# A recurrent layer with a routed expert layer: in steps with a tile, seven projection products behind the transposes of h, and the tile's product last

## The chip, the cores and the metric

The kernel runs on one core of a Trainium2 chip. The metric is the device time of one execution in microseconds (us), lower is better.

## The reference

Two layers and a residual. The first is a recurrence over T = 64 steps on N = 128 sequences of width D = 256. The second sends each of the 8192 tokens to one of E = 8 experts and adds the weighted result to the token's input.

```python
xW = jnp.einsum('ntd,dh->nth', x, Wx) + b
def step(prev_h, xw_t):
    next_h = jnp.tanh(prev_h @ Wh + xw_t)
    return (next_h, next_h)
_, hs = jax.lax.scan(step, h0, jnp.swapaxes(xW, 0, 1))
...
logits = jnp.einsum('bsd,ed->bse', h, router_w) + router_b
weights = jnp.max(softmax(logits)); top1 = argmax
y = (h @ expert_w[top1].T + expert_b[top1]) * weights
out = x + y
```

## The kernel before

The work is written as one loop over steps t on every engine, each with its own hand-written order. Steps 0 to 63 are the steps of the recurrence; the loop runs on to step 94 for the tiles that are left.

**The recurrence.** All products are in float32r with operands split into a high and a low part, three products in place of one. The accumulator of step t is `acc[t % 3]`, [128 sequences, 264 columns] in PSUM: 256 of h and 8 router logits of the step before. TensorE fills it in four pieces. `project_begin` and `project_end` add the bias and x times Wx: four products, and three (one with the last low weight, two with the low part of x). `recur_high` adds the high part of h, `hh`, times both parts of Wh and of the router weights (four products), `recur_low` the low part, `hl` (two products), and signals `pre_ready`. ScalarE then does `tanh` into `rows`, and signals `h_ready`; TensorE transposes h in two halves (`turn_h`, into `hTp`); ScalarE casts each half into `hh`, VectorE subtracts and gets `hl`. That is the chain that goes round once a step.

**The tiles.** After every few steps the tokens so far are sorted by expert. VectorE picks each token's expert (`choose`), TensorE counts ranks with small products (`rank`), VectorE makes the slots (`place`), and GpSimd scatters the rows into DRAM, `sorted_rows`. A table of full tiles of 128 rows of one expert is made on VectorE in parts and through one small product on TensorE (`table`). SyncE loads the tiles (`ring`), four steps ahead of use or more. Each step from 22 on, without 27 and 28, has one tile q: TensorE transposes tile q+1 (`turn`, into `tTp`), ScalarE casts it (`hs_hi`), VectorE makes its low part (`hs_lo`), and TensorE multiplies tile q with the expert's matrix (`product`: seven products into `py`, with register operations between them that find the matrix). VectorE finishes it (`tile_out`), and GpSimd scatters the result into `out`. 40 steps of the recurrence have a tile; 31 tiles are left for the steps after.

**The order on TensorE in a step t of the recurrence before the change**: `turn_h(t)`, `project_end(t+2)`, a table's product if due, `recur_high(t+1)`, `turn(q+1)`, `product(q)`, `recur_low(t+1)`, `project_begin(t+3)`, and `rank` if due (every fourth step, t divisible by four). Every engine takes its instructions in that written order; nothing is rescheduled. Every eighth step or so TensorE's sequencer also reads the table of the next round from memory (`entries`), between `turn` and `product`.

**Buffers that matter.** `hTp` and `tTp` are one bank (or pair) each, so the next transpose waits for VectorE's subtraction; `py` is one bank, so the next product waits for `tile_out`; `acc` has three. `product` and `recur_low` write different banks. GpSimd issues one indirect DMA for each column of tokens and one for each tile.

**The order of the other engines in a step.** ScalarE: `tanh(t)`, the logits' copy, the two casts `hh`, a cast of x, the exponentials, the cast of tile q+1. VectorE: `hl` twice, a table's copy, the low part of x, `choose`, `place`, the table's parts, `hs_lo` of tile q+1, and `tile_out` of tile q last.

Of the kernel before, what the change touches and what calls it, by code (L numbers as in the profile page):

```python
# [14 lines left out]
T = 64  # L15
# [35 lines left out]
RANK_LATE = {n + 1: r for r, n in enumerate(ENDS) if n < SLOW}  # L51
# [28 lines left out]
TILE_AT = {s: q for q, s in enumerate(STEP)}  # L80
# [16 lines left out]
def rnn_moe_kernel(nc, xT, x, cT, Wx, WhR, b2, weT, be, out):  # L97
    ctx = ExitStack()
    with ctx:
# [171 lines left out]
        def members(r):  # L271
            return (ENDS[r - 1] if r else 0), ENDS[r]
# [17 lines left out]
        def entries(eng, row, j, lo, hi, most):  # L290
            return nc.values_load_multi_w_load_instructions(
                tab[row:row + 1, COLS[j] + lo:COLS[j] + hi], engines=[eng.engine], min_val=0, max_val=most,
                skip_runtime_bounds_check_because="the table holds nothing else")[1]
# [442 lines left out]
        def _(pe):  # L736
            def mm(out_, lhsT, rhs, start=False, stop=False):
                return nc.tensor.matmul(out_, lhsT, rhs, start=start, stop=stop, skip_group_check=True)  # L738

            def project_begin(t):  # L740
                a, u, cols = acc[t % NA], t // 2, slice(t % 2 * P, (t % 2 + 1) * P)
                if t >= NA:

                    pe.wait_ge(h_ready, t - NA + 1)
                    if t > NA:
                        pe.wait_ge(lg_ready, t - NA)
                mm(a[:, 0:HW], two_ones[:, :], b_parts[:, :], start=True)
                pe.wait_ge(xhi_ready, u)
                mm(a[:, 0:D], x_hi[u % XP][:, 0, cols], wx_hi[:, 0, :])
                mm(a[:, 0:D], x_hi[u % XP][:, 0, cols], wx_lo[:, 0, :])  # L750
                mm(a[:, 0:D], x_hi[u % XP][:, 1, cols], wx_hi[:, 1, :])

            def project_end(t):
                a, u, cols = acc[t % NA], t // 2, slice(t % 2 * P, (t % 2 + 1) * P)
                mm(a[:, 0:D], x_hi[u % XP][:, 1, cols], wx_lo[:, 1, :])
                pe.wait_ge(xlo_ready, u)
                for k in range(KC):
                    last = mm(a[:, 0:D], x_lo[u % XP][:, k, cols], wx_hi[:, k, :])
                if t % 2:
                    last.then_inc(x_done, 1)  # L760
# [13 lines left out]
            def recur_low(t):  # L774
                n = slice(0, HW) if t < T else slice(D, HW)
                for k in range(KC):
                    pe.wait_ge(lo_ready, KC * (t - 1) + k + 1)
                    last = mm(acc[t % NA][:, n], hl[:, k, :], whr_hi[:, k, n], stop=(k == KC - 1))
                last.then_inc(pre_ready, 1)

            def turn_h(t):
                v, use, s = unit(t)
                pe.wait_ge(h_ready, t + 1)
                for k in range(KC):
                    nc.tensor.transpose(hTp[k][:, 0:P], rows[v][:, s, k * P:(k + 1) * P],  # L785
                                        ident[:, :]).then_inc(tr_ready, 1)

            def rank(r):
                lo, hi = members(r)
                n = hi - lo  # L790
                pe.wait_ge(oh_ready, r + 1)
                if r:

                    pe.wait_ge(slots_ready, r)
                    pe.wait_ge(cum_ready, r)
                stored = len([n for n in TABLES if n < ENDS[r]])
                if stored:
                    pe.wait_ge(tab_ready, stored)
                if ENDS[r] in TABLES:
                    for s in range(lo, hi):  # L800
                        mm(p_cnt, ones[:, :], oh[:, s, :], start=(s == lo))
                    mm(p_cnt, ones[:, :], cum[:, :], stop=True)
                mm(p_rank[:, 0:n, :], tri[:, :], oh[:, lo:hi, :], start=True)
                for s in range(lo, hi - 1):
                    mm(p_rank[:, s + 1 - lo:n, :], ones[:, :],
                       oh[:, s, :].rearrange("p (o e) -> p o e", o=1).to_broadcast([P, hi - 1 - s, E]))
                mm(p_rank[:, 0:n, :], ones[:, :], cum[:, :].rearrange("p (o e) -> p o e", o=1).to_broadcast([P, n, E]),
                   stop=True).then_inc(rank_ready, 1)

            def table(j):  # L810
                n = FIRST[j + 1] - FIRST[j]
                pe.wait_ge(tabc_ready, j + 1)
                mm(p_tab[:, 0:n], tile_cols[:, :], ident[:, 0:n], start=True, stop=True).then_inc(tabp_ready, 1)

            def overlaps():
                pe.wait_ge(tab_ready, FINAL + 1)
                pe.wait_ge(over_ready, 1)
                mm(p_over, ones[:, :], over_at[:, :], start=True, stop=True).then_inc(overp_ready, 1)
# [54 lines left out]
            for t in range(LAST + 1):  # L873
                if t < T:
                    turn_h(t)
                if t + 2 < T:
                    project_end(t + 2)
                if t in copy:
                    table(copy[t])
                if t == COPY[T] + 1:  # L880
                    overlaps()
                if t < T:
                    recur_high(t + 1)
                q = TILE_AT.get(t + 1)
                if q is not None:
                    turn(q)
                if q is not None and q in FIRST:
                    j = ROUND_OF[q]
                    pe.wait_ge(tab_ready, j + 1)
                    upcoming = entries(pe, 1, j, 0, FIRST[j + 1] - FIRST[j], (E - 1) * D)  # L890
                q = TILE_AT.get(t)
                if q is not None:
                    if q == 0:
                        pe.wait_ge(we_ready, 8)
                        pe.wait_ge(be_ready, 4)
                    if q in FIRST:
                        matrix_at = upcoming
                    product(q, matrix_at[q - FIRST[ROUND_OF[q]]])
                if t < T:
                    recur_low(t + 1)  # L900
                if t in RANK_LATE:
                    rank(RANK_LATE[t])
                if t + 3 < T:
                    project_begin(t + 3)
                if t in RANK:
                    rank(RANK[t])
# [32 lines left out]
```

## Time and profile before

| | us |
|---|---|
| median of 3 runs | 253.34 (253.06 to 255.49) |
| the profiled execution | 254.94 |
| its span, first to last instruction | 252.7 |
| TensorE, matmuls busy | 227.8 (90%) |
| VectorE busy | 170.2 (67%) |
| GpSimd busy | 139.5 (55%) |
| mean granted TensorE clock | 0.952 of full |

Times in the profile are of one execution. "PE" is TensorE's matmuls, "PEld" its weight loads, "ACT" ScalarE, "DVE" VectorE, "POOL" GpSimd, "SPq" SyncE's queue. A matmul's start is when it begins to stream, its end is modelled and overlaps the next, so the pace of TensorE is read from starts. A busy TensorE is therefore not one that moves without gaps.

### The profile page before, as it was taken

To read this page: it belongs to the slowest core of one execution; us is meant where nothing else is said; L and a number is where in the kernel's file an instruction comes from. 1 tells how busy PE (TensorE), PEld (TensorE's weight loads), DVE (VectorE), ACT (ScalarE), POOL (GpSimd) and SP (SyncE) were. 2 spreads that over 40 slices of the span, in tenths; PEclk is the share of its full clock that TensorE was granted. 3 is DMA by queue.
4 is the path that set the end of the run, shared out by engine and by line. 5 is a ranking of instruction groups with operands and counts; after the bars stand their busy time and mean duration, and the time that the engine had idled before them with its cause. 6 is when DMAs were issued, how large, how long until landed. Compare 5 with 4: busy or idle time off the path is not lost.

```text
span 252.7 us, 5968 instructions
## 1 busy us (share of the span) xinstructions
PE 227.8 (90%) x1748; PEld 204.3 (81%) x1748; DVE 170.2 (67%) x721; ACT 111.1 (44%) x396; POOL 139.5 (55%) x168
## 2 busy tenths in 40 slices
PE   7999999999999999999999999999987799999400
PEld 3788889788998999899989998999976699999300
DVE  0557777876866676678766776677777868898400
ACT  2677777645354445353535353534333113233100
POOL 8000743446464656566665747474747666677760
PEclk9999999999999999999999999999999659999855
DMA  6999997779989888969797989248975359997210
GB/s 211 395 378 383 396 347 240 281 203 384 342 243 307 307 297 283 317 240 324 259 286 281 344 287 325 80 180 243 347 233 195 140 169 383 290 299 237 88 57 0
DMA packets 31669, 66.98 MB, mean 265 GB/s; under 512 B 4241, under 2 KB 13077, under 8 KB 31510
## 3 DMA queue, kind: packets, MB, share of 16 engines
q1 hardware_dynamic: 22692, 40.52, 49.3%
q0 software_dynamic: 8528, 25.70, 27.0%
q10 hardware_dynamic: 420, 0.40, 0.6%
q8 instruction: 15, 0.25, 0.4%
q14 instruction: 14, 0.11, 0.1%
HBM read 38.75 MB, written 28.77 MB: 267 GB/s over the span
## 4 chain that ended last, share of the span: by engine, by line
PE 82%; DVE 4%; DMA 3%; issue 3%; ACT 2%; POOL 2%; ACTq 0%; DVEq 0%; POOLq 0%
PE acc L738 47%; PE py L738 17%; PE hTp L785 10%; PE tTp L825 5%; DMA whr<-WhR 2%; ACT rows L451 2%; POOL out L404 2%; PE prk L738 2%; PE hTp L825 2%; DMA out<-tile_out,tile_id 1%; DVE tile_out L690 1%; DVE hl L554 1%; DVE hs_lo L678 1%; DVE scan L628 0%; ACT hh L460 0%
## 5 line engine op out<-in xcount | busy, mean ns | idle before, releaser
L393 POOL DMA_INDIRECT sorted_rows<-rows,slot x64 | 62.8, 981 | 61.2 <-DVE slot L608 45.9
L404 POOL DMA_INDIRECT out<-tile_out,ring x55 | 55.4, 1007 | 38.8 <-DVE tile_out L690 26.2
L554 DVE TENSOR_TENSOR hl<-hTp,hh 128x128 fp32r<-128x128 f32 x128 | 31.3, 286 | 41.6 <-ACT hh L460 41.5
L451 ACT ACTIVATE rows<-acc 128x256 f32<-128x256 f32 x64 | 24.6, 384 | 37.9 <-PE acc L738 37.9
L738 PE MATMUL acc<-whr_hi,hh 128*128 128x264 f32 (+1 forms) x128 | 40.4, 336 | 0.5 <-ACT hh L460 0.5
L738 PE MATMUL acc<-wx_lo,x_hi 128*128 128x256 f32 x124 | 39.9, 322 | 0.0
L460 ACT CAST hh<-hTp 128x128 fp32r<-128x128 f32 x128 | 27.8, 269 | 25.1 <-PE hTp L785 25.1
L490 ACT CAST hs_hi<-tTp 128x256 fp32r<-128x256 f32 x52 | 19.4, 373 | 38.0 <-PE tTp L825 38.0
L738 PE MATMUL acc<-whr_lo,hh 128*128 128x264 f32 (+1 forms) x128 | 34.1, 286 | 0.0
L738 PE MATMUL acc<-wx_hi,x_hi 128*128 128x256 f32 x124 | 31.8, 279 | 0.0
L785 PE MATMUL hTp<-ident,rows 128*128 128x128 f32 x128 | 27.6, 297 | 1.6 <-ACT rows L451 0.8
L738 PEld LDWEIGHTS acc<-whr_hi,hh 128*128 128x128 f32 x128 | 24.0, 187 | 6.1 <-ACT hh L460 0.8
L690 DVE SCALAR_TENSOR_TENSOR tile_out<-py,ring 128x256 f32<-128x256 f32 x52 | 25.0, 480 | 4.0 <-PE py L738 2.7
L738 PE MATMUL py<-we_hi,hs_hi 128*128 x104 | 27.4, 286 | 0.0
L738 PE MATMUL py<-we_lo,hs_hi 128*128 x104 | 27.3, 285 | 0.0
L738 PE MATMUL acc<-whr_hi,hl 128*128 128x264 f32 (+1 forms) x128 | 26.2, 286 | 1.0 <-DVE hl L554 0.5
L678 DVE TENSOR_TENSOR hs_lo<-tTp,hs_hi 128x256 fp32r<-128x256 f32 x52 | 22.0, 423 | 4.5 <-ACT hs_hi L490 2.5
L738 PE MATMUL acc<-wx_hi,x_lo 128*128 128x256 f32 x124 | 24.6, 279 | 0.0
L738 PEld LDWEIGHTS acc<-whr_lo,hh 128*128 128x128 f32 x128 | 24.2, 189 | 0.0
L738 PEld LDWEIGHTS acc<-wx_lo,x_hi 128*128 128x128 f32 x124 | 23.4, 189 | 0.0
L738 PEld LDWEIGHTS acc<-wx_hi,x_hi 128*128 128x128 f32 x124 | 23.3, 188 | 0.0
L785 PEld LDWEIGHTS hTp<-ident,rows 128*128 128x128 f32 x128 | 13.0, 140 | 11.2 <-ACT rows L451 11.2
(126 smaller groups left out, 516.6 us busy)
## 6 DMA issues: line engine op xcount, KB each, us to landing
ring<-sorted_rows SPq DMA_DIRECT2D x71, 264.0 KB, 4.5
rows<-x SPq DMA_DIRECT2D x16, 512.0 KB, 7.9
xg<-xT SPq DMA_DIRECT2D x15, 512.0 KB, 6.5
sorted_rows<-filler SPq DMA_DIRECT2D x8, 264.0 KB, 9.1
ring<-weT SPq DMA_DIRECT2D x1, 2048.0 KB, 11.6
sorted_rows<-rows,slot POOLq DMA_INDIRECT x64, 6.5
out<-tile_out,ring POOLq DMA_INDIRECT x55
xg<-xT SPq DMA_DIRECT2D x1, 384.0 KB, 5.9
```

The source lines that it names most:

```text
L393: pool.indirect_dma_start(out=srt[:, :], out_offset=bass.IndirectOffsetOnAxis(ap=slot[:, t:t + 1], axis=0), in_=rows[v][:, s, :], in_offse ...
L404: pool.indirect_dma_start(out=out_rows, out_offset=bass.IndirectOffsetOnAxis(ap=index, axis=0), in_=tile_out[q % RO][:, :], in_offset=None ...
L451: nc.scalar.activation(rows[v][:, s, 0:D], acc[t % NA][:, 0:D], ACT.Tanh).then_inc(h_ready, 1)
L460: nc.scalar.copy(hh[:, k, :], hTp[k][:, 0:P]).then_inc(hi_ready, 1)
L490: nc.scalar.copy(hs_hi[q % RP][:, :, :].rearrange("p k n -> p (k n)"), turned[q][:, 0:D]).then_inc(t_hi, 1)
L554: V.tensor_tensor(hl[:, k, :], hTp[k][:, 0:P], hh[:, k, :].bitcast(F32), ALU.subtract).then_inc(lo_ready, 1)
L678: V.tensor_tensor(hs_lo[q % RP][:, :, :].rearrange("p k n -> p (k n)"), turned[q][:, 0:D], hs_hi[q % RP][:, :, :].rearrange("p k n -> p (k ...
L690: V.scalar_tensor_tensor(out=tile_out[q % RO][:, :], in0=made[q][:, 0:D], scalar=tile_in[q % RB][:, COL_W:COL_W + 1], in1=tile_in[q % RB][ ...
L738: return nc.tensor.matmul(out_, lhsT, rhs, start=start, stop=stop, skip_group_check=True)
L785: nc.tensor.transpose(hTp[k][:, 0:P], rows[v][:, s, k * P:(k + 1) * P], ident[:, :]).then_inc(tr_ready, 1)
L825: last = nc.tensor.transpose(turned[q][:, k * P:(k + 1) * P], tile_in[q % RB][:, k * P:(k + 1) * P], ident[:, :])
```

## The change

In a step with a tile, `project_begin(t+3)` goes up behind `project_end(t+2)`, so that seven products of the projections stand behind the transposes of h. `recur_low(t+1)` goes ahead of `product(q)`, which is now the last of the step but for `rank`. In a step without a tile the order stays. No instruction is added or taken away, and no other engine's order is touched.

```diff
                 if t + 2 < T:
                     project_end(t + 2)
+                busy = TILE_AT.get(t) is not None
+                if busy and t + 3 < T:
+                    project_begin(t + 3)
                 if t in copy:
                     table(copy[t])
...
+                if t < T:
+                    recur_low(t + 1)
+                if t in RANK_LATE:
+                    rank(RANK_LATE[t])
+                if not busy and t + 3 < T:
+                    project_begin(t + 3)
                 q = TILE_AT.get(t)
...
                     product(q, matrix_at[q - FIRST[ROUND_OF[q]]])
-                if t < T:
-                    recur_low(t + 1)
-                if t in RANK_LATE:
-                    rank(RANK_LATE[t])
-                if t + 3 < T:
-                    project_begin(t + 3)
                 if t in RANK:
                     rank(RANK[t])
```

TensorE's order before, in a step with a tile: from the transposes of h (L785) over the last three products of one projection to `recur_high`, whose weights are `hh`.

```order
 L785 MATMUL hTp<-ident,rows 128x128 [waits h_ready]
 L785 MATMUL hTp<-ident,rows 128x128
 L738 MATMUL acc<-wx_lo,x_hi 128x256
 L738 MATMUL acc<-wx_hi,x_lo 128x256 [waits xlo_ready]
 L738 MATMUL acc<-wx_hi,x_lo 128x256
 L738 MATMUL acc<-whr_hi,hh 128x264 [waits hi_ready]
```

The same place after the change.

```order
 L785 MATMUL hTp<-ident,rows 128x128 [waits h_ready]
 L785 MATMUL hTp<-ident,rows 128x128
 L738 MATMUL acc<-wx_lo,x_hi 128x256
 L738 MATMUL acc<-wx_hi,x_lo 128x256 [waits xlo_ready]
 L738 MATMUL acc<-wx_hi,x_lo 128x256
 L738 MATMUL acc<-b_parts,two_ones 128x264 [waits lg_ready,h_ready]
 L738 MATMUL acc<-wx_hi,x_hi 128x256 [waits xhi_ready]
 L738 MATMUL acc<-wx_lo,x_hi 128x256
 L738 MATMUL acc<-wx_hi,x_hi 128x256
 L738 MATMUL acc<-whr_hi,hh 128x264 [waits hi_ready]
```

Seven products in place of three now stand between the transposes and the first user of `hh`.

TensorE's order before at the end of a step with a tile: the last two products of the tile (`py`), `recur_low` (weights `hl`), four products of the projection, and the next step's transposes.

```order
 L738 MATMUL py<-we_hi,hs_lo 128x256 [waits t_lo]
 L738 MATMUL py<-we_hi,hs_lo 128x256
 L738 MATMUL acc<-whr_hi,hl 128x264 [waits lo_ready] x2
 L738 MATMUL acc<-b_parts,two_ones 128x264 [waits lg_ready,h_ready]
 L738 MATMUL acc<-wx_hi,x_hi 128x256 [waits xhi_ready]
 L738 MATMUL acc<-wx_lo,x_hi 128x256
 L738 MATMUL acc<-wx_hi,x_hi 128x256
 L785 MATMUL hTp<-ident,rows 128x128 [waits h_ready]
```

The same place after the change, with the register operations that belong to the tile's product.

```order
 L738 MATMUL acc<-whr_hi,hl 128x264 [waits lo_ready] x2
 L738 ISA [waits t_o]
 L738 MATMUL py<-be_parts,two_ones 128x256
 L738 REGISTER_ALU [waits t_hi]
 L738 MATMUL py<-we_hi,hs_hi 128x256
 L738 REGISTER_ALU
 L738 MATMUL py<-we_lo,hs_hi 128x256
 L738 REGISTER_ALU
 L738 MATMUL py<-we_hi,hs_hi 128x256
 L738 REGISTER_ALU
 L738 MATMUL py<-we_lo,hs_hi 128x256
 L738 MATMUL py<-we_hi,hs_lo 128x256 [waits t_lo]
```

Where four products stood between `recur_low` and the next transposes of h, the tile's seven stand now.

## Rows read from the trace of the kernel before

**Rows 1.** The page: busy us and share of the span; forty slices of the granted clock.

```profile
PE 227.8 (90%) x1748; PEld 204.3 (81%) x1748; DVE 170.2 (67%) x721; ACT 111.1 (44%) x396; POOL 139.5 (55%) x168
...
PEclk9999999999999999999999999999999659999855
```

**Rows 2.** Waits, whole span: who waited for whom, us in total, times, longest.

```profile
PEld hTp L785 <- ACT rows L451: 11.2, 48, 0.7
...
PEld tTp L825 <- DMA ring<-sorted_rows: 0.2, 1, 0.2
```

**Rows 3.** Timeline of TensorE, one step (35): start, us, engine, line, what.

```profile
100.04 0.44 PE L785 MATMUL hTp<-ident,rows 128*128 128x128 f32 x2
100.24 0.37 PE L738 MATMUL acc<-wx_lo,x_hi 128*128 128x256 f32 x1
100.44 0.40 PE L738 MATMUL acc<-wx_hi,x_lo 128*128 128x256 f32 x2
100.73 0.39 PE L738 MATMUL acc<-whr_hi,hh 128*128 128x264 f32 x1
100.95 0.28 PE L738 MATMUL acc<-whr_lo,hh 128*128 128x264 f32 x1
...
101.32 0.38 PE L825 MATMUL tTp<-ident,ring 128*128 128x128 f32 x2
...
102.36 0.40 PE L738 MATMUL acc<-whr_hi,hl 128*128 128x264 f32 x2
102.60 0.28 PE L738 MATMUL acc<-b_parts,two_ones 128*128 128x264 f32 x1
...
102.95 0.28 PE L738 MATMUL acc<-wx_hi,x_hi 128*128 128x256 f32 x1
103.30 0.44 PE L785 MATMUL hTp<-ident,rows 128*128 128x128 f32 x2
```

**Rows 4.** The same step on ScalarE and VectorE, with what they waited for.

```profile
100.41 0.43 ACT L460 CAST hh<-hTp 128x128 fp32r<-128x128 f32 x2 [0.36 <-PE hTp L785]
100.71 0.49 DVE L554 TENSOR_TENSOR hl<-hTp,hh 128x128 fp32r<-128x128 f32 x2 [0.78 <-ACT hh L460]
...
101.74 0.37 ACT L490 CAST hs_hi<-tTp 128x256 fp32r<-128x256 f32 x1 [0.90 <-PE tTp L825]
...
102.63 0.48 DVE L690 SCALAR_TENSOR_TENSOR tile_out<-py,ring 128x256 f32<-128x256 f32 x1
...
102.86 0.39 ACT L451 ACTIVATE rows<-acc 128x256 f32<-128x256 f32 x1 [0.74 <-PE acc L738]
```

**Rows 5.** Timeline of TensorE: starts of steps 37, 40 and 45; first product with `hh` in step 40.

```profile
107.01 0.42 PE L785 MATMUL hTp<-ident,rows 128*128 128x128 f32 x2
...
116.64 0.44 PE L785 MATMUL hTp<-ident,rows 128*128 128x128 f32 x2
...
117.41 0.37 PE L738 MATMUL acc<-whr_hi,hh 128*128 128x264 f32 x1
...
133.23 0.42 PE L785 MATMUL hTp<-ident,rows 128*128 128x128 f32 x2
```

**Rows 6.** Windows: busy of each engine, then granted clock, DMA share, GB/s.

```profile
59.50:96.83 37.33, 36.72 (x294) 33.62 (x294) 26.60 (x123) 17.71 (x68) 21.27 (x22) 1.00 0.90 303
96.83:152.50 55.67, 55.15 (x443) 50.47 (x442) 39.59 (x166) 26.36 (x99) 34.25 (x35) 1.00 0.88 295
```

**Rows 7.** Loads of tiles: a round's first issues on SyncE, and landing times.

```profile
94.46 1.36 SPq L316 DMA_DIRECT2D ring<-sorted_rows  x3
...
DMA to landing us min/median/max: 2.7/4.6/11.6
```

**Rows 8.** Timeline: TensorE at step 62, GpSimd in the tail.

```profile
189.21 0.44 PE L785 MATMUL hTp<-ident,rows 128*128 128x128 f32 x2 [0.47 <-ACT rows L451]
...
217.15 0.99 POOL L404 DMA_INDIRECT out<-tile_out,ring  x1 [1.19 <-DVE tile_out L690]
...
244.24 0.98 POOL L404 DMA_INDIRECT out<-tile_out,tile_id  x1 [0.30 <-DMA out<-tile_out,tile_id]
```

## The prediction

> **What bounds the kernel now.** I read the page first. TensorE is busy 90% of the span, the next engine, VectorE, 67% [rows 1]. That says where to look, not that TensorE has no gaps, for ends of matmuls are modelled. So the second view is the waits: the transposes of h waited for tanh 48 times, 11.2 us in all, 0.23 us each [rows 2]. The third is the timeline of one step with a tile, read by starts [rows 3]. Products without a wait start 0.117 us apart: the last three of the projection's four go from 102.60 to 102.95. At two places the pace breaks, both on the chain of the recurrence:
> - Ahead of `hh`. The pair of x's low products starts at 100.44, so the next was due at 100.44 + 2 x 0.117 = 100.67; it starts at 100.73, since `hh` comes from ScalarE's casts [rows 4], and the product behind it only at 100.95, 0.22 later where 0.12 is the pace. Lost: 0.05 + 0.10 = 0.15 us.
> - Ahead of the transposes. The last product starts at 102.95, the transposes were due at 103.07 and start at 103.30: 0.23 us. They wait for tanh, which starts at 102.86 and takes 0.39. The two transposes then stand 0.05 further apart than after a full queue: the whole of `turn_h` needs 0.20 to the next product here (100.04 to 100.24), where the tile's transposes with the same shape need 0.14.
>
> So a step of 3.26 us (100.04 to 103.30) holds 0.15 + 0.23 + 0.05 = 0.43 us in which TensorE stands. Steps 37 to 39 took 9.63 us together, 3.21 each (107.01 to 116.64) [rows 5], so this step is a long one; the others of its kind (with a tile, neither rank nor table) are spread about 3.21 by 0.05. Without its gaps this step is 3.26 - 0.43 = 2.83; I take 2.82 us as the length without gaps, and 3.22 - 2.82 = 0.40 as what a step of this kind loses.
>
> The load of the memory system is the second resource: the DMA engines are busy 0.90 and 0.88 in the two stretches up to 152.5 us [rows 6].
>
> **The change, part by part.**
>
> *Seven products behind the transposes.* Before, the first user of `hh` stands 0.69 us behind the first transpose (100.04 to 100.73) and waits. Now its turn comes at 0.14 + 7 x 0.117 + about 0.09 for the first product behind transposes (100.24 to 100.44 is 0.20, not 0.117) = 1.05 us, so the cast has 0.36 us to spare. A table step shows it already: with two more products in front, `hh` is used 0.77 behind the transposes [rows 5], with no wait. The saving is 0.15. `project_begin` brings its own waits along: for the copy of the logits, which follows tanh at once on ScalarE, ahead of the casts, and for `x_hi`, made two steps earlier. I cost them at nothing; ScalarE's order hides them, and if that cover went, the price would be one 0.16 us copy a step.
>
> *`recur_low` moved up.* It is now due at 1.05 + 4 x 0.12 + 0.14 = 1.67 us behind the first transpose. `hl` is finished 1.16 behind it now (100.71 + 0.49 against 100.04) [rows 4]. Slack 0.5 us.
>
> *The product last.* From the start of the pair in `recur_low` to the transposes the chain needs 103.30 - 102.36 = 0.94 us. The products now between them take 2 x 0.12 + 7 x 0.117 = 1.06 us. So tanh comes 0.1 us early and the 0.23 go. This is the thinnest margin. ScalarE casts tile q+1 in between: `turn` starts at 1.53, the cast 0.42 later as before (101.32 to 101.74) at 1.95, and tanh is due at 1.67 + 0.50 (102.36 to 102.86) = 2.17. The casts of `hh` show what ScalarE needs from one to the next: a pair of 0.27 us each fills 0.43, so 0.16 for half the width, about 0.28 for the full one; tanh could start at 2.23 in place of 2.17, which uses 0.06 of the 0.1. Bounds: all of 0.28 saved, or with ScalarE never overlapping (cast to 2.32, tanh 0.39) the transposes at 2.76 against 2.82, still in time. I take all of it.
>
> *VectorE behind it.* `tile_out` is now ready to start 0.38 us behind the tile's last product, that is 0.26 into the next step; it stands in VectorE's queue ahead of `hl`, and takes 0.48. It ends at 0.74, where `hl` starts at 0.67 today. So `hl` may slip by up to 0.07, against 0.5 of slack. In the table steps VectorE is full: `hs_lo` and `tile_out` already end past the step. In sum it is busy 26.60 of 37.33 us [rows 6]; over four steps of 2.82 that makes some 82%.
>
> *Steps in which other work hides the wait.* Steps divisible by four carry a rank, whose small products stand ahead of the transposes in both orders. Six of them with a tile (24, 32, 40, 48, 56, 60) carry a table's product too: both gaps are covered there before, and I give them 0.07 each. Three (36, 44, 52) have the gap at `hh` and a read of the table: 0.2 each. Steps 61 and 62 have nothing or little behind `recur_low` today, and TensorE stands idle for 0.47 us ahead of step 62 [rows 8]; there the whole product covers: 0.64 and 0.44.
>
> *The sum.* 28 plain steps (22, 23, 25, 26, then three in four from 29 to 59) x 0.40 = 11.2; 6 x 0.07 = 0.4; 3 x 0.2 = 0.6: 12.2 us when step 61 starts, 13.3 us when step 63 does. Steps before 22, 27 and 28 are unchanged.
>
> *What of it reaches the end.* In the tail GpSimd issues one result every 1.29 us, without a gap from 217.15 to 244.24 (21 intervals of 1.29 are 27.1) [rows 8], so TensorE alone does not set the end. That series hangs on tiles that were loaded after the last scatters, and these stand in a GpSimd queue that is full from step 61 on. So I count the 12.2 of step 61 and not the 13.3. The granted clock falls to half from about 199 to 208 us [rows 1], behind a stretch with gaps of 0.5 to 1.2 us on TensorE; the same stretch follows step 63 in either kernel, so I keep the dip. If it stayed away, the gaps of GpSimd ahead of 217.15 would close, up to 3.3 us; if it lasted as long but fell later, 1 to 2 us could be lost.
>
> 12.2 us off the profiled execution (254.94, span 252.7) is 242.7; that one was 1.6 us over the median, so against the median of 253.34 it gives **241.1 us**.
>
> A rule weighed. Row first: ahead of a product that had no wait, its weight load starts about 0.11 us before it; at 100.73 both start together, and the next product is 0.22 away [rows 3]. The Trainium skill ("TensorE: Matmul & The Clock Gate", What happens when you issue a matmul) says that TensorE pulls weight loads ahead of matmuls in flight, while the matmuls stay in order. By that rule the load after a wait is exposed and a removed wait gives back the load too, as in my sum. Without it only the waits proper, 0.05 + 0.23, would come back: 28 x 0.28 = 7.8, with the other 1.0 a gain of 8.8, and 244.5 us. This trace agrees with the rule, so I hold to the sum.
>
> **The rivals.**
>
> *Memory becomes the limit* (18%). The two stretches move 303 and 295 GB/s at shares of 0.90 and 0.88 [rows 6]. Shortened by 8 x 0.4 = 3.3 us and by about 5.5 us, with the same bytes, they need shares of 0.90 x 37.33 / 34.0 = 0.99 and 0.88 x 55.67 / 50.2 = 0.98. If the engines cannot be kept busy for more than 0.95 of the time, the 93.0 us of both stretches shorten only to 93.0 x 0.89 / 0.95 = 87.1, a gain of 5.9 where 8.8 was meant, so 2.9 less: 244.0 us. It would show first in the loads of tiles, above all in a round's first one: issued at 94.46 it is used 1.28 us into step 36 (as 101.32 in step 35), at 104.58: 10 us for a landing of 4.6 in the median and 11.6 at most [rows 7]. The steps in between shorten this to about 7.6 us. A few stalls of 1 to 3 us there give 244 to 247. Against it: one wait of 0.2 us for a tile's load in the whole trace [rows 2].
>
> *A wait takes the place of the ones removed* (9%). ScalarE's order or the queue ahead of VectorE delays tanh or `hl`, and half of the 0.28 ahead of the transposes stays: 28 x 0.14 = 3.9 less, 245 us.
>
> *Slower* (3%). VectorE's order turns into a loop of its own: `tile_out` waits for the product at the step's end, `hl` stands behind it, `recur_low` behind `hl`, then the product again. Its length is product to `tile_out` 0.38 + 0.48, `hl` twice 0.49, a wait each way of 0.1, and the eleven products from `recur_low` on, 1.0 us: 2.5 us, under 2.82. It decides only from a `tile_out` that starts over 0.5 us late in every step, and would have to start 0.9 us late to pass 3.22: at 3.3 us a step, 28 x 0.1 = 3 us slower, 256 us.
>
> *The move doesn't matter* (4%): something outside TensorE's order, such as GpSimd's issues (eight of about 1.28 us in four steps, 10.3 of now 11.7 us), sets the pace: within 1%, 252 us.
>
> **How the numbers follow.** My forecast has 66%: 241.1, itself from 238.8 (no dip of the clock) to 243. The range reaches over the memory rival and the partial wait up to 246; about 1 in 6 is left out. Faster by over 1% (about what a measurement of this kernel can tell from no change) is the forecast, the memory rival and the partial wait: 0.93; same 0.04; slower 0.03.
>
> **What would show it.** Steps with a tile start 2.82 us apart, and from step 37 to 45 (26.22 us now [rows 5]) about 23.5; the wait of the transposes for tanh falls from 48 cases to those of the steps without tiles, fewer than 20; `hh`'s product starts 1.05 us behind the transposes and the next 0.20 or less behind it; step 61 starts at 173.8. The prediction is wrong if TensorE waits at `tTp` for a load, at `hl` for VectorE, if tanh still sets the start of a step, or if the tail's 1.29 us series starts as late as now.

## The result, and the profile after

The changed kernel takes 240.21 us (median of 4 runs, 239.14 to 240.41), the kernel before, run beside it, 253.56 (253.06 to 255.49). The ratio is 0.9451, with a 95% interval of 0.9394 to 0.9509: 13.9 us faster, by 12.4 to 15.4. The profiled execution took 240.08 us, with a span of 237.9 and a mean granted clock of 0.963; before it was 254.94, 252.7 and 0.952. (Of one experiment, `vector_more`, the profiled execution was a disturbed one, 245.8 us: the median of its other three is 241.31, and its ratio is made of these.)

The page of the changed kernel, with the lines that answer to [rows 1]:

```profile
PE 214.1 (90%) x1748; PEld 200.4 (84%) x1748; DVE 170.2 (72%) x721; ACT 107.9 (45%) x396; POOL 144.0 (61%) x168
...
PEclk9999999999999999999999999999998599999955
```

TensorE's share is 90% as before, with 14.8 us less of span. The share did not tell of the gaps: the same 1748 matmuls are 13.7 us less busy now, so most of the idle time that went had been counted as busy. The waits do tell, of the whole span, against [rows 2]:

```profile
PEld hTp L785 <- ACT rows L451: 3.8, 18, 0.3
...
PEld tTp L825 <- DMA ring<-sorted_rows: 0.7, 1, 0.7
```

The transposes of h waited for tanh 48 times before and 18 times now; the 18 are all at the end of steps without a tile. In the recurrence one tile was late, by 0.7 us.

The timeline of TensorE in the same step as in [rows 3], step 35, now 2.82 us long:

```profile
95.91 0.38 PE L785 MATMUL hTp<-ident,rows 128*128 128x128 f32 x2
96.04 0.37 PE L738 MATMUL acc<-wx_lo,x_hi 128*128 128x256 f32 x1
96.25 0.40 PE L738 MATMUL acc<-wx_hi,x_lo 128*128 128x256 f32 x2
96.49 0.29 PE L738 MATMUL acc<-b_parts,two_ones 128*128 128x264 f32 x1
...
96.85 0.28 PE L738 MATMUL acc<-wx_hi,x_hi 128*128 128x256 f32 x1
96.97 0.28 PE L738 MATMUL acc<-whr_hi,hh 128*128 128x264 f32 x1
97.09 0.29 PE L738 MATMUL acc<-whr_lo,hh 128*128 128x264 f32 x1
...
97.46 0.38 PE L825 MATMUL tTp<-ident,ring 128*128 128x128 f32 x2
97.60 0.49 PE L738 MATMUL acc<-whr_hi,hl 128*128 128x264 f32 x2
...
98.73 0.38 PE L785 MATMUL hTp<-ident,rows 128*128 128x128 f32 x2
```

Read by starts: `hh` is used 1.06 us behind the transposes, 0.12 behind the product ahead of it, and the next follows after 0.12. Before, it was used 0.29 behind the start of a pair that takes 0.24 here, and the next followed after 0.22. `hl` is used 1.69 behind the transposes. The transposes themselves take 0.13 to the next product, as the tile's do, where they took 0.20; only the step from that product to the one behind it is still 0.21 (96.04 to 96.25). ScalarE and VectorE in this step, against [rows 4]:

```profile
96.19 0.48 DVE L690 SCALAR_TENSOR_TENSOR tile_out<-py,ring 128x256 f32<-128x256 f32 x1 [0.31 <-PE py L738]
96.22 0.43 ACT L460 CAST hh<-hTp 128x128 fp32r<-128x128 f32 x2 [0.45 <-PE hTp L785]
96.59 0.48 DVE L554 TENSOR_TENSOR hl<-hTp,hh 128x128 fp32r<-128x128 f32 x2
...
97.88 0.37 ACT L490 CAST hs_hi<-tTp 128x256 fp32r<-128x256 f32 x1 [1.23 <-PE tTp L825]
98.18 0.38 ACT L451 ACTIVATE rows<-acc 128x256 f32<-128x256 f32 x1
```

`hh` is ready by 96.65 and used at 96.97; `hl` is ready by 97.07 and used at 97.60. tanh starts behind ScalarE's cast of the tile, 0.58 us after the pair with `hl`, and the transposes follow it after 0.55.

Where the time went, in the two profiled executions. A step starts where its transposes of h start as matmuls, for step 61 at these rows, before and after:

```profile
186.00 0.44 PE L785 MATMUL hTp<-ident,rows 128*128 128x128 f32 x2
```

```profile
173.05 0.42 PE L785 MATMUL hTp<-ident,rows 128*128 128x128 f32 x2
```

| stretch | before | after | difference |
|---|---|---|---|
| start of the span to step 0 | 9.74 | 9.12 | -0.62 |
| step 0 to step 61 | 176.26 | 163.93 | -12.33 |
| step 61 to GpSimd's last issue | 58.24 | 56.36 | -1.88 |
| from there to the end of the span | 8.48 | 8.47 | -0.01 |

The first three differences are 14.8 us of span together. The first lies ahead of anything the change touches. The second is the change. The third needed the experiments.

### The profile page after: what moved, and what is told of

It is laid out like the page before. It is cut to its first block, busy times and chain, and to the rows that moved or that the text cites. A ratio compares the mean times of both kernels' runs of the same rounds, so it can differ in the third digit from the quotient of the medians.

```text
span 237.9 us, 5968 instructions
## 1 busy us (share of the span) xinstructions
PE 214.1 (90%) x1748; PEld 200.4 (84%) x1748; DVE 170.2 (72%) x721; ACT 107.9 (45%) x396; POOL 144.0 (61%) x168
## 4 chain that ended last, share of the span: by engine, by line
PE 78%; DVE 5%; DMA 5%; issue 4%; POOL 2%; ACT 1%; ACTq 0%; DVEq 0%; POOLq 0%
PE acc L738 47%; PE py L738 17%; PE hTp L785 7%; PE tTp L825 4%; DMA out<-tile_out,tile_id 3%; POOL out L404 2%; DMA whr<-WhR 2%; PE prk L738 2%; DVE tile_out L690 1%; DVE hs_lo L678 1%; PE hTp L825 1%; DVE hl L554 1%; DVE scan L628 0%; ACT hh L460 0%; ACT hs_hi L490 0%
## 5 line engine op out<-in xcount | busy, mean ns | idle before, releaser
L393 POOL DMA_INDIRECT sorted_rows<-rows,slot x64 | 68.2, 1066 | 54.2 <-DVE slot L608 35.5
L404 POOL DMA_INDIRECT out<-tile_out,ring x55 | 54.5, 991 | 26.4 <-DVE tile_out L690 13.7
L738 PE MATMUL acc<-whr_hi,hh 128*128 128x264 f32 (+1 forms) x128 | 37.1, 310 | 0.5 <-ACT hh L460 0.5
L738 PE MATMUL acc<-whr_hi,hl 128*128 128x264 f32 (+1 forms) x128 | 29.6, 312 | 1.7 <-issue 1.2
L785 PE MATMUL hTp<-ident,rows 128*128 128x128 f32 x128 | 25.8, 283 | 0.1
L738 PEld LDWEIGHTS acc<-whr_hi,hl 128*128 128x128 f32 x128 | 19.5, 189 | 2.9 <-issue 2.1
## 6 DMA issues: line engine op xcount, KB each, us to landing
ring<-weT SPq DMA_DIRECT2D x1, 2048.0 KB, 10.8
```

What stands on the lines that cost most here:

```text
L393: pool.indirect_dma_start(out=srt[:, :], out_offset=bass.IndirectOffsetOnAxis(ap=slot[:, t:t + 1], axis=0), in_=rows[v][:, s, :], in_offse ...
L404: pool.indirect_dma_start(out=out_rows, out_offset=bass.IndirectOffsetOnAxis(ap=index, axis=0), in_=tile_out[q % RO][:, :], in_offset=None ...
```

## The experiments

Ratios are to the kernel before, run on the same chip beside each, and edits are to the changed kernel. A "plain step" is a step with a tile, without rank or table, from one start of the transposes to the next. 28 count, and their average is 3.207 us before and 2.825 in the changed kernel.

**Each half of the change alone.** `proj_only` moves only `project_begin`: the tile's product stays ahead of `recur_low`.

```diff
-                if t < T:
-                    recur_low(t + 1)
-                if t in RANK_LATE:
-                    rank(RANK_LATE[t])
-                if not busy and t + 3 < T:
-                    project_begin(t + 3)
                 q = TILE_AT.get(t)
...
                     product(q, matrix_at[q - FIRST[ROUND_OF[q]]])
+                if t < T:
+                    recur_low(t + 1)
+                if t in RANK_LATE:
+                    rank(RANK_LATE[t])
+                if not busy and t + 3 < T:
+                    project_begin(t + 3)
```

> Only the first half of the change: in steps with a tile seven products of the projections stand behind the transposes of h, but the tile's product stays ahead of recur_low, so nothing stands between recur_low and the next transposes. Theory of cover (two separate waits, each hidden by the products that stand behind its source): the 0.15 us at hh go, but the chain of 0.94 us from recur_low over tanh to the transposes is now covered by the pair itself alone (0.24 us); a plain step takes 2.82 + 0.70 + 0.05 = 3.57 us, 0.35 more than before, 28 times 9.8 us; the steps with rank or table lose about 0.45 each, 4 us. So about 267 us, slower than the kernel before (253.5). Rival (what counts is that the projections stand together, or that hh is covered): 28 x 0.15 = 4.2 us faster than before, 249 us.

Measured: 263.87 us, ratio 1.04 (1.0334 to 1.0465), plain steps of 3.530 us. Its waits and two places of its timeline:

```profile
PEld hTp L785 <- ACT rows L451: 28.1, 57, 0.8
...
PE hTp L785 <- ACT rows L451: 17.2, 39, 0.5
```

```profile
105.44 0.40 PE L738 MATMUL acc<-whr_hi,hl 128*128 128x264 f32 x2
...
106.37 0.44 PE L785 MATMUL hTp<-ident,rows 128*128 128x128 f32 x2 [0.53 <-ACT rows L451]
...
107.47 0.29 PE L738 MATMUL acc<-whr_hi,hh 128*128 128x264 f32 x1
```

Seven products behind the transposes do what they should (`hh` 1.10 behind them, no wait), but the four that covered tanh are gone and nothing took their place: 0.93 us from `hl` to the transposes, bare. That is the length of the chain which the prediction put at 0.94. Half of the change is 10 us slower than none.

`product_last_only` moves only `recur_low` ahead of the product; `project_begin` stands behind the product in every step.

```diff
-                if busy and t + 3 < T:
-                    project_begin(t + 3)
...
                     product(q, matrix_at[q - FIRST[ROUND_OF[q]]])
+                if t + 3 < T:
+                    project_begin(t + 3)
```

> Only the second half: recur_low ahead of the tile's product, project_begin behind the product, three products behind the transposes as before. Theory of cover: tanh is hidden by eleven products, its 0.23 + 0.05 us go, the 0.15 us at hh stay; plain steps of 2.97 us, 31 x 0.15 = 4.7 us over the changed kernel: about 245 us, two thirds of the gain. Rival (the halves work only together, or the whole gain is this half): 253 or 240 us.

Measured: 246.77 us, ratio 0.9713 (0.9653 to 0.9772), plain steps of 2.976. From its timeline, step 39:

```profile
110.86 0.38 PE L785 MATMUL hTp<-ident,rows 128*128 128x128 f32 x2
...
111.49 0.39 PE L738 MATMUL acc<-whr_hi,hh 128*128 128x264 f32 x1
111.71 0.29 PE L738 MATMUL acc<-whr_lo,hh 128*128 128x264 f32 x1
...
113.82 0.38 PE L785 MATMUL hTp<-ident,rows 128*128 128x128 f32 x2
```

The gap ahead of the transposes is gone, the one at `hh` is back: 0.22 to the next product. In the average of plain steps the product last is worth 3.207 - 2.976 = 0.23 us, and the four products at `hh` another 0.15. Both halves are needed for 0.38, and only this one pays alone. The plain steps were as expected (2.97), but the time came out 1.8 us above what was: steps 21, 36 and 44, with the sequencer's read of the table (last section), took 3.29, 3.94 and 4.23 us, together 1.9 more than in the changed kernel (2.79, 3.56 and 3.25).

**How many of the tile's products must stand behind `recur_low`.** `three_ahead` and `one_ahead` split the tile's product in steps of the recurrence: part 0 is its first three products, or its first one, part 1 the others.

```diff
+                    if t < T:
+                        product(q, matrix_at[q - FIRST[ROUND_OF[q]]], 0)
+                if t < T:
+                    recur_low(t + 1)
...
+                if q is not None:
+                    product(q, matrix_at[q - FIRST[ROUND_OF[q]]], 1 if t < T else None)
```

> The changed kernel, but in steps of the recurrence the first three of the tile's seven products stand ahead of recur_low and four behind, as many as the projection had there before. Theory of cover: the chain of 0.94 us is covered by 2 + 4 products of 0.117 = 0.71 us, so 0.23 + 0.05 us come back in 28 steps: 7.8 us, about 248 us, with plain steps of 3.10 us. Rival (the gain comes from the place of recur_low ahead of the tile, or from anything but the number of products behind it): no difference, 240 us.

> The same with one product of the tile ahead of recur_low and six behind. Theory of cover: 8 x 0.118 = 0.94 us, just the length of the chain: 240 to 241.5 us, plain steps of 2.82 to 2.87 us. If the margin is in truth smaller than the 0.1 us of the prediction (ScalarE's cast of the next tile delays tanh), steps of 2.90 us or more and over 242 us.

Measured: `three_ahead` 248.04 us, ratio 0.9748 (0.968 to 0.9815), plain steps 3.064. `one_ahead` 241.84, 0.9534 (0.9473 to 0.9595), 2.830. The waits of the first, then of the second, both from 60 to 178 us:

```profile
PEld hTp L786 <- ACT rows L452: 6.6, 29, 0.3
```

```profile
PEld hTp L786 <- ACT rows L452: 0.3, 1, 0.3
```

With four behind, the transposes wait 0.23 for tanh, as before the change, which also had four products there: cover 2 x 0.12 + 4 x 0.117 = 0.71 against a chain of 0.94. With six behind (0.94) one wait is left, behind step 27, which has no tile, and the changed kernel has it too. A step of `one_ahead`, from the pair with `hl` to the transposes:

```profile
104.34 0.40 PE L739 MATMUL acc<-whr_hi,hl 128*128 128x264 f32 x2
...
105.27 0.39 PE L786 MATMUL hTp<-ident,rows 128*128 128x128 f32 x2
```

That is 0.93 us, as long as the bare chain of `proj_only`: nothing is left of the margin, and nothing is lost yet. Its plain steps are 0.005 us longer than with seven behind (2.830 and 2.825), its table steps 0.04 (3.22 and 3.18), and the two ratios overlap. So six products cover the chain and the seventh is margin; four leave 0.23 bare.

**Memory.** `fewer_bytes` loads, for the residual, one of four columns of x from the seventh group on, so its output is incomplete; `more_bytes` loads each of these three times, twice into a spare buffer.

```diff
+                n = GS if v < NU else 1
+                sp.dma_start(rows[v % NU][:, 0:n, COL_X:COL_X + D],
+                             x[:, v * GS:v * GS + n, :]).then_inc(xn_in[v % NU], 16)
```

```diff
+                for n in range(2 if v >= NU else 0):
...
+                    sp.dma_start(spare[n][:, :, :], x[:, v * GS:(v + 1) * GS, :]).then_inc(spare_in[n], 16)
```

> The changed kernel with less memory traffic: from the seventh group on only one of four columns of x is loaded for the residual (the other three keep the values of an earlier group; the rest of the computation is all there). That takes 10 loads of 512 KB down to 128 KB, 3.8 MB of some 28 MB in the stretch up to step 52. Theory (TensorE's order sets the pace, memory has room): the time stays within 0.5 us of the changed kernel's 240.2, while the DMA share there falls from 0.93 to about 0.81. Rival (memory already holds steps back): 1 to 3 us faster.

> The changed kernel with each load of x for the residual from the seventh group on done three times, twice into a buffer that nobody reads (the output is complete): 10 MB more in about 90 us, a demand of some 430 GB/s in place of 320. Theory: the loads of tiles and of x have 5 us and more of slack, but this demand is more than the stretch can carry, so steps wait for data: 5 to 15 us slower, and the waits stand at tTp for tiles' loads and at the casts of x. If the time stays within 1 us, memory was never near to a rival, and the DMA share is no measure of a limit.

Measured: `fewer_bytes` 239.82 us, ratio 0.9452 (0.9392 to 0.9512). `more_bytes` 247.28, 0.9739 (0.9688 to 0.9789). The windows of 59.5 to 93.5 and 93.5 to 143.8 us (busy of PE, PEld, DVE, ACT, POOL, then granted clock, DMA share, GB/s) of the changed kernel, against [rows 6], of `fewer_bytes` and of `more_bytes`:

```profile
59.50:93.50 34.00, 33.46 (x295) 32.74 (x294) 26.71 (x123) 16.77 (x68) 21.99 (x22) 1.00 0.94 330
93.50:143.80 50.30, 50.08 (x447) 49.60 (x447) 39.64 (x167) 25.39 (x100) 36.27 (x35) 1.00 0.92 312
```

```profile
59.50:93.50 34.00, 33.47 (x295) 32.75 (x294) 26.75 (x123) 16.78 (x68) 21.09 (x22) 1.00 0.80 267
93.50:143.80 50.30, 49.95 (x447) 49.59 (x446) 39.63 (x167) 25.30 (x100) 36.31 (x35) 1.00 0.81 281
```

```profile
59.50:93.50 34.00, 29.89 (x234) 28.89 (x234) 20.65 (x90) 13.53 (x54) 16.40 (x17) 0.90 0.98 369
93.50:143.80 50.30, 49.98 (x445) 49.34 (x444) 39.80 (x174) 24.49 (x97) 36.23 (x35) 1.00 1.04 397
```

In the first two TensorE does the same matmuls in each window; a fifth and a tenth less of GB/s change nothing, and plain steps are 2.825 in both. In `more_bytes` the second window moves 397 GB/s at a share of 1.04, and TensorE does 445 matmuls in it where the changed kernel does 447; its plain steps there take 2.79 to 2.86, as in the changed kernel. Its loss is one stall, at one of the first tiles:

```profile
70.86 0.69 PE L834 MATMUL tTp<-ident,ring 128*128 128x128 f32 x2 [3.67 <-DMA ring<-sorted_rows]
```

That step (24) took 8.22 us in place of 3.18, and the next 4.48 in place of 2.85: the granted clock was at half for 6.8 us behind the wait. Together that is 6.7 of the 7.1 us lost. The stall is not shown to be one of bandwidth. The load of that tile was issued at 58.88, behind two spare loads on SyncE:

```profile
56.58 2.13 SPq L316 DMA_DIRECT2D spare<-x  x2
58.88 1.37 SPq L323 DMA_DIRECT2D ring<-sorted_rows  x2
```

In the changed kernel it was issued at 54.01, 4.9 us earlier, and the stall is 3.67 us. Landings of tiles took at most 11.8 us here and 10.8 there, so SyncE's order alone can account for it. So memory does not limit the changed kernel at 330 GB/s, nor do the DMA engines; what a single late tile can cost is shown too.

**VectorE's slack.** `vector_more` adds a subtraction of 0.42 us to VectorE for each tile in the recurrence, ahead of `hs_lo`.

```diff
                 dve.wait_ge(t_hi, q + 1)
+                if STEP[q] < T:
+                    step(V.tensor_tensor(spare[:, :], turned[q][:, 0:D],
+                                         hs_hi[q % RP][:, :, :].rearrange("p k n -> p (k n)").bitcast(F32),
+                                         ALU.subtract))
```

> The changed kernel with one more VectorE operation in each tile of the recurrence, ahead of hs_lo and of its size (0.42 us and a wait for its end, 0.5 us together; its result is read by nobody). Theory (VectorE has about half a microsecond of slack behind tile_out): plain steps keep 2.82 us, only the steps behind the table's parts lose 0.1 to 0.2 each: 240.5 to 242 us. Rival (the loop product, tile_out, hl, recur_low is close to setting the pace): 28 to 40 steps x 0.3 = 8 to 12 us slower.

Measured: 242.23 us, ratio 0.9519 (0.9464 to 0.9574). Plain steps took 2.844. VectorE in one of them:

```profile
109.25 0.47 DVE L695 SCALAR_TENSOR_TENSOR tile_out<-py,ring 128x256 f32<-128x256 f32 x1
109.64 0.48 DVE L555 TENSOR_TENSOR hl<-hTp,hh 128x128 fp32r<-128x128 f32 x2
```

0.42 us more on VectorE leaves 26 of the 28 plain steps as they were (the median is 2.827 in both kernels); steps 26 and 57 took 0.13 and 0.41 more. VectorE, at 79% of these stretches (39.64 of 50.30 us above), is no rival for the bound. In sum that is 0.5 us; the ratio stands 0.007 over the changed kernel's, and the two intervals overlap.

**The end.** Four kernels: `old_end` takes the old order from step 61 on. `end_filled` adds 13 idle products of `hh` ahead of the table's product in steps 64 and 65, into a bank no longer used. `gpsimd_tail_more` gives GpSimd three memsets of a dead buffer in steps 80, 83 and 86. `changed_again` is the changed kernel unchanged.

```diff
+                if t < 61:
+                    if t < T:
+                        recur_low(t + 1)
...
                     product(q, matrix_at[q - FIRST[ROUND_OF[q]]])
+                if 61 <= t < T:
+                    recur_low(t + 1)
```

```diff
+FILL = {64: 9, 65: 4}
...
+                if t in FILL:
+                    for _ in range(FILL[t]):
+                        mm(acc[(T - 2) % NA][:, 0:D], hh[:, 0, :], whr_hi[:, 0, 0:D], start=True, stop=True)
```

```diff
+                if t in (80, 83, 86):
+                    pool.memset(xg[(t - 80) // 3][:, :, :], 0.0)
```

> The changed kernel, but from step 61 on the old order (the tile's product ahead of recur_low), which gives back the 0.64 and 0.44 us of steps 61 and 62. The prediction counted the gain of step 61 and not that of step 63, since the tail hangs on GpSimd's queue: by that, no change, 240.2 us. Rival (the tail follows TensorE's chain of step 63): 1.1 us slower, 241.3 us.

> The changed kernel with 13 more products on TensorE in its idle time behind step 63: nine ahead of the table's product of step 64, four in step 65, into a part of an accumulator that nobody reads. The profiled runs so far fall in two groups: the granted clock is at half for 6.8 us behind step 63 or for 10.2, and from step 61 to the last issue on GpSimd pass 56.4 to 56.9 us in the first group and 57.8 to 58.2 in the second. Theory (the clock falls because of the idle time there, and sets what is left of the tail beside GpSimd's queue): without idle time the clock stays at its full level, the same stretch takes 56 us or less, and the time is 0.5 to 1.5 us below the changed kernel's. Rival (GpSimd's queue alone sets the tail, the length of the slow clock is a by-product): within 0.3 us of the changed kernel, whatever the clock does.

> The changed kernel with three more memsets on GpSimd in the tail (steps 80, 83 and 86, each of 128 x 1024 float32 in a buffer that is no longer used; by the rows of a 128 x 2048 memset, 1.79 us, an estimate of 0.9 us each). Theory (the tail's results leave GpSimd back to back, so its queue sets the end): 2.7 us later and a little for the issues, 243 us. Rival (TensorE or the loads set the end of the tail): under 1 us.

> The changed kernel once more, on the same chip and in the same rounds as the two others, as their base: 240.2 us within 0.5; in its profile plain steps of 2.81 us, and either length of the slow clock.

Measured:

| kernel | us | ratio (95%) | order from step 61 | half-clock stretch | step 61 to GpSimd's last issue |
|---|---|---|---|---|---|
| before | | | old | 10.2 | 58.24 |
| changed | 240.21 | 0.9451 (0.9394 to 0.9509) | new | 6.8 | 56.36 |
| `changed_again` | 240.89 | 0.9452 (0.9411 to 0.9493) | new | 6.8 | 56.44 |
| `old_end` | 241.32 | 0.9482 (0.9427 to 0.9537) | old | 10.2 | 58.09 |
| `proj_only` | 263.87 | 1.04 (1.0334 to 1.0465) | old | 6.8 | 56.60 |
| `three_ahead` | 248.04 | 0.9748 (0.968 to 0.9815) | split | 10.2 | 57.83 |
| `end_filled` | 240.76 | 0.9459 (0.9421 to 0.9496) | new | none | 56.70 |
| `gpsimd_tail_more` | 243.57 | 0.9551 (0.9511 to 0.9592) | new | 10.2 | 59.56 |

`product_last_only`, `one_ahead`, `fewer_bytes` and `more_bytes` have 6.8 and 56.91, 56.41, 56.34 and 56.67; `vector_more` has 10.2 and 58.01. `changed_again` came out 0.2 us above what was expected of it. The clock's stretch in the windows of the kernel before, of the changed one and of `end_filled`, the engines as above:

```profile
197.80:208.00 10.20, 8.97 (x47) 8.03 (x46) 7.63 (x41) 1.49 (x4) 6.71 (x8) 0.50 0.48 158
```

```profile
182.60:189.40 6.80, 6.01 (x31) 5.22 (x30) 5.86 (x39) 1.23 (x4) 5.28 (x6) 0.50 0.41 149
```

```profile
182.60:189.40 6.80, 5.33 (x42) 4.25 (x41) 6.13 (x40) 1.23 (x4) 5.28 (x6) 1.00 0.43 156
```

A granted clock of 0.50 is the 1.2 GHz level. It came behind idle gaps of 1.2 us and less on TensorE, and products stand 0.21 us apart in it where they stand 0.117 at 2.4 GHz. GpSimd over the same stretch, with its idle time in brackets, of the changed kernel, of `old_end` and of `gpsimd_tail_more`:

```profile
174.47 0.98 POOL L404 DMA_INDIRECT out<-tile_out,ring  x1 [1.23 <-DVE tile_out L690]
...
202.32 0.99 POOL L404 DMA_INDIRECT out<-tile_out,ring  x1 [1.19 <-DVE tile_out L690]
...
229.41 0.99 POOL L404 DMA_INDIRECT out<-tile_out,tile_id  x1 [0.30 <-DMA out<-tile_out,tile_id]
```

```profile
195.60 0.98 POOL L404 DMA_INDIRECT out<-tile_out,ring  x1 [1.22 <-DVE tile_out L690]
...
197.65 0.98 POOL L404 DMA_INDIRECT out<-tile_out,ring  x1 [1.07 <-DVE tile_out L690]
...
204.75 0.99 POOL L404 DMA_INDIRECT out<-tile_out,ring  x1 [0.95 <-DVE tile_out L690]
```

```profile
204.36 0.99 POOL L404 DMA_INDIRECT out<-tile_out,ring  x1 [1.06 <-DVE tile_out L692]
...
213.08 0.99 POOL L416 MEMSET xg<- 128x1024 f32 x1
...
233.95 0.98 POOL L404 DMA_INDIRECT out<-tile_out,tile_id  x1 [0.30 <-DMA out<-tile_out,tile_id]
```

What follows. Both kernels have a pause of 1.2 us near step 61 (174.47; 175.17 in `old_end`). Behind it, in the changed kernel with 6.8 us of half clock, GpSimd pauses once for over 0.4 us, 1.19 us ahead of its last 22 issues. In `old_end` with 10.2 us TensorE's tiles fall behind, and GpSimd pauses for 1.22, 1.07 and 0.95 us, and once for 0.54. The time of the tail goes with the length of the stretch, not with the order from step 61 on: `proj_only` has the old order and 56.60, `three_ahead` a new one and 57.83. With no half clock behind step 63 nothing more comes back (`end_filled`, 56.70 and the same total within its interval): that bears out its rival, GpSimd's queue, and not its theory. And GpSimd does set it: in `gpsimd_tail_more` its last 22 issues took 233.95 - 204.36 = 29.59 us, where 229.41 - 202.32 = 27.09 is the rule, 2.50 more, and the total rose by 2.7 over `changed_again`. Its tail, less those 2.5, is 57.1, between the two groups. `old_end`'s median is where its rival had it (241.3), but its ratio is not told apart from the changed kernel's; its trace is what speaks.

The order alone does not fix the length. `gpsimd_tail_more` differs from the changed kernel only in GpSimd's work from step 80 on, long behind the stretch, and had 10.2 us where the changed kernel had 6.8 twice. What goes with the length, in every trace with such a stretch but that of `product_last_only`, is the moment at which the clock fell, counted from the product that ends TensorE's idle gap of 1.1 to 1.3 us in step 64. Where it fell up to 1.2 us behind that product the stretch lasted 6.8 us, and where it fell 1.7 to 2.5 us behind it, 10.2 (changed kernel 0.7, before 1.7, `gpsimd_tail_more` 2.5). What sets that moment was not settled, and so it isn't shown that the shorter stretch belongs to the change.

## Why the prediction was right, and where it was off

The forecast, 241.1 us, was 0.9 over the median, with 12.2 us of gain where medians show 13.35 and the ratio 13.9.

- *Where the gaps are.* Right, both. A step without gaps was taken as 2.82 and is 2.825 on the average; 0.40 a step was taken, 0.382 measured, x 28 = 10.7 for 11.2. The split was 0.15 at `hh` (0.15 measured, `product_last_only` against the changed kernel), 0.23 and 0.05 ahead of and in the transposes (0.23 measured together). The plain steps are not alike: those right behind a step with a rank gained 0.33, the next ones 0.38 and the third ones 0.44. Step 35, which was read, is a third one, and step 26 gained 0.37.
- *`hh` 1.05 behind the transposes and 0.36 to spare.* 1.06, ready 0.32 us early. `project_begin`'s own waits cost nothing. *`recur_low` due at 1.67, slack 0.5.* 1.69, and 0.53.
- *The chain of 0.94 against a cover of 1.06.* Right, and the experiments pin it: 0.93 bare in `proj_only`, 0.23 missing with four products, nothing to speak of with six. The cover was 1.13 in truth (97.60 to 98.73), for the pair with `hl` now stands behind the tile's transposes, where the second product starts 0.2 and not 0.12 behind the first. ScalarE's cast did push tanh, by as much as was feared: tanh started 2.27 behind the transposes where 2.23 was the late case; it was in time all the same.
- *`tile_out` slips into the next step.* It starts 0.28 in and `hl` 0.68, against 0.26 and up to 0.74. No cost, and `vector_more` shows room for 0.42 more.
- *Table steps, 0.07 each; steps with an entry, 0.2 each.* The first were 0.08 to 0.09 in five of the six (3.27 to 3.18 in the most), but 0.58 in step 60 (3.76 to 3.18), which has a read of the table too. The second were 0.16, 0.39 and 0.11 in the profiled executions (3.72, 3.64, 3.78 before, 3.56, 3.25, 3.67 after), and the read of the table moves a step by more than that from kernel to kernel. Sum to step 61: 12.33 measured, 12.2 forecast. That it is so close is in part luck: the plain steps gave 0.5 less than forecast, the table steps 0.6 more (1.0 for 0.4), most of it in step 60. Steps 37 to 45 took 23.45, forecast 23.5; step 61 starts at 173.05, forecast 173.8, and of those 0.75, 0.62 was there at step 0.
- *The rule on weight loads.* The removed waits gave back 0.38 a step, not 0.28: the gap in starts behind a waiting product, 0.22 for 0.12, went with the wait. "TensorE: Matmul & The Clock Gate" of the Trainium skill ("What happens when you issue a matmul") says that loads are pulled ahead of matmuls in flight, and the time agrees with it: without the rule it would have been 244.5, above the interval of the ratio. The runs don't separate the rule from another cause of that 0.1.
- *Only 12.2 of the 13.3 reach the end.* The choice was right in what it says of GpSimd: steps 61 to 63 did get 1.20 us shorter (1.1 forecast), and `proj_only` reaches GpSimd's last issue in 56.60 us with the old order there. But the tail was still 1.9 us shorter, where the prediction had 0. The step that failed is "the same stretch follows step 63 in either kernel, so I keep the dip": the stretch is not a fixed thing. It was 10.2 us before and 6.8 after, and the tails of all kernels but one fall into two groups by it: that is the missing term. Shown is that they go together and how GpSimd's pauses carry it; that the change made the stretch shorter is not, for `gpsimd_tail_more` has the change and 10.2 us. The remark that without a dip up to 3.3 us more would come back was too high: `end_filled`, without it, has a tail 1.5 us shorter than before, no more than kernels with 6.8 us of it.
- *The rivals.* Memory, at 18% the largest, was the worst judged: a cap of 0.95 on the share was assumed, and a share of 1.04 was carried at full pace. By the rows of before the cap came to some 320 GB/s (303 at 0.90); 330 were carried at 0.94 here, and 397 in `more_bytes`. The shares did not grow as the stretches shrank either: 0.99 and 0.98 were worked out, 0.94 and 0.92 measured. The Trainium skill has this ("Perfetto Trace Analysis", Roofline): it puts the practical ceiling of a core that is alone at about 120% of 358 GB/s. The runs agree as far as 397. A stall of the kind that its text described exists in `more_bytes`, where the load was also issued 4.9 us late, but not in the changed kernel, where the one late tile cost 0.7 us. A wait in place of the removed ones: none in a plain step. The VectorE loop: not there. "It doesn't matter": no.

## What to carry to other kernels

Read TensorE's pace from starts, and price a gap as the wait plus what the next product loses behind it. When a loop's chain leaves an engine and comes back, count the independent products between its two ends on that engine and set the number against the chain's length: here seven and six covered 0.94 us, four did not, and moving the projection's products without the tile's lost 10 us in place of winning 14. Then ask what sets the end of the program: a gain in the loop passes a full queue in the tail only as far as the queue's start moves.

## What the runs showed that was not expected

- The read of a round's table into TensorE's sequencer, of the changed kernel (ns, least/median/most, nine of them):

```profile
L291 PEldq TENSOR_LOAD <-tab x9: 337/1106/1297, 56.9 to 202.6; - x9
```

It takes between 0.34 and 1.3 us here and up to 1.84 in other kernels, and differs from kernel to kernel with the same order; step 36 took 3.08 us in `fewer_bytes`, 3.40 in `changed_again`, 3.56 in the changed kernel and 3.94 in `product_last_only`. In step 36 of the changed kernel the read started at 99.65, 0.64 us ahead of the array's start of the transposes that stand before it in the order (100.29), and took 1.19. So the sequencer was about 0.6 us ahead, and what the read took beyond that was idle time of the array:

```profile
100.89 0.48 PE L738 MATMUL acc<-whr_hi,hl 128*128 128x264 f32 x2 [0.23 <-issue]
```

There it was 0.23 us; in a longer read of 1.54 us, in `old_end`, 0.58. This is part of the spread between kernels that no theory of the order explains.

- The DMA share exceeded 1 (1.04 at 397 GB/s) while the kernel ran at full pace, so a share near 1 was no sign here that the limit was near.
- The granted clock fell to its 1.2 GHz level behind step 63, for 6.8 us in the changed kernel and for 10.2 in `gpsimd_tail_more`, whose order there is the same, and 13 products of 256 columns in the idle time kept it at 2.4 GHz there.
